# An early region of 20 graphs instead of 16, and a first table of eight expert tiles that is prepared while the last graphs are dispatched

## The chip, the cores and the metric

The kernel runs on one core of a Trainium2 chip. The metric is the device time of one execution in microseconds (us). A core has five engines that run side by side and wait for each other by semaphores: TensorE (PE; PEld are its weight loads), VectorE (DVE), ScalarE (ACT), GpSimd (POOL) and SyncE (SP), which here issues most of the transfers.

## The reference

There are 32 graphs of 256 nodes with 128 features, so 8192 tokens. Two layers follow each other, and each adds its result to x.

```python
x = x + _L0_gnn_ref(_layernorm(x), adj, W, a)       # graph attention over 256 nodes, then elu
x = x + _L0_ffn_ref(_layernorm(x), Wr, br, W1, b1, W2, b2)

# in the second layer, for the 8192 tokens xf:
topk_logits, topk_idx = jax.lax.top_k(xf @ Wr + br, 2)     # 64 experts, two for each token
gates = jax.nn.softmax(topk_logits, axis=1)
for e in range(64):
    h = jax.nn.relu(xf @ W1[e] + b1[e])                    # 128 -> 256
    out = out + combine[:, e:e + 1] * (h @ W2[e] + b2[e])  # 256 -> 128
```

## The kernel before

The kernel computes only the two chosen experts of each token. It has three stages.

**Graph stage.** A software pipeline runs over `n`, and each step of it does a different piece of work for graphs `n`, `n - 1`, ... `n - 5` (on TensorE up to `n - 7`). For a graph `g` VectorE makes the normalized rows (`normal_rows`), TensorE the router's logits, VectorE the two best experts (`tops`, `top_names`, `one_hots`), TensorE counts how many tokens each expert has had so far (`rank`), and VectorE turns that into a place for each token and choice (`own_ranks`, `places`, the last of which writes `dest`). GpSimd then scatters the rows of the graph to DRAM, with four indirect transfers for each graph (line 454), 128 in all. Each row goes to the place of its expert.

**Two regions.** The rows go to `early_rows` for the graphs below `MID` (16) and to `late_rows` for the others. In each region each expert has a piece of its own, and tiles of 128 rows are cut from it. What an expert has left in the early region after its last full tile, fewer than 128 rows, is copied in front of its piece of the late region. That is 64 transfers from DRAM to DRAM (`copy_left`, lines 365 to 369), which SyncE issues in loops of eight with the last two parts of the experts' weights between them. They can begin when the rows of the first `MID` graphs have landed.

**Plan.** 192 tiles of 128 rows hold all tokens. Which expert a tile belongs to (`tile_e`) and where its rows begin (`tile_r`) is computed on the chip. The part for the early region is worked out during the graph stage (`half_counts`, `half_rest`, `early_edges`, `early_tiles`), the part for the late region after the last graph, in a chain that goes to and fro between VectorE and TensorE. TensorE computes unused products meanwhile (`hold_clock`, line 1162, 8 + 11 + 26 of them, set by `GAP_WARM`).

**Tile loop.** 24 turns of 8 tiles. For each tile SyncE loads 128 rows (lines 395 and 401; the place is read from `tile_r`), TensorE transposes them (line 1182), VectorE copies the result and the expert's weights and biases (lines 950 to 958), TensorE multiplies by the first weights (1189), ScalarE applies relu (596), TensorE multiplies by the second weights (1207, 1209), VectorE copies the result (986), and GpSimd scatters it to DRAM (462). The names `xin`, `yout` and `ydest` are buffers, of which the tile loop has four, four and eight; before, `xin` and `yout` lie in `tok`, the buffer from which the graphs' rows are scattered. `words_of` (line 262) reads words of a table into registers of an engine. In the first turn the three tiles `0`, `1`, `2` are prepared ahead (`AHEAD = 3`).

**End.** Eight loads bring the results back in, and VectorE and ScalarE sum them with the gates and write `x` out.

Each engine carries out its instructions in the order in which they are written, so a wait holds up all that follows on that engine. On SyncE the order is: weights and pads by count of graphs, copies, loads of the tiles.

Of the kernel before, what the change touches and what calls it, by code (L numbers as in the profile page):

```python
# [9 lines left out]
P = 128  # L10
NG, NN, D = 32, 256, 128
# [6 lines left out]
HALF = T // 2  # L18
PAD_A, PAD_B = P, 2 * P
REG_A, REG_B = HALF + PAD_A, HALF + PAD_B  # L20
MID = NG // 2
# [20 lines left out]
COPY_TURNS = 3  # L42
TURNS = TILES // UN
AHEAD = 3
NB = 4
# [3 lines left out]
def build(nc, x, adj, W, a, Wr, br, W1, b1, W2, b2, out):  # L49
# [12 lines left out]
    with ctx:  # L62
# [15 lines left out]
        def early(*shape, dt=F32, parts=P):  # L78
# [7 lines left out]
            if len(shape) == 3:  # L86
# [4 lines left out]
        h = [early(GT, HE + 2) for _ in range(NH)]  # L91
        score = [early(GT, NN) for _ in range(2)]
        pT = [early(GT, NN) for _ in range(2)]
# [3 lines left out]
        pad = early(ROW)  # L97
        b1_sb = early(HID, parts=NE)
        centre = early(P)
        ones1 = early(P, parts=1)  # L100
        starts_a = early(NE, parts=1)
        starts_b = early(NE, parts=1)
# [46 lines left out]
        dest = [sb(f"dest{i}", [P, GT * TOPK], U32) for i in range(2 * NR)]  # L149
# [13 lines left out]
        wide = sb("wide", [P, 2 * (P + WB + HC * P)])  # L163
# [7 lines left out]
        xin = [tok[:, i, :] for i in range(NB)]  # L171
        res_v = w1b[:, :, :].rearrange("p e w -> p (e w)")[:, 0:TOPK * NT * D]\
            .rearrange("p (t k d) -> p t k d", k=TOPK, t=NT)
        XIN_ROWS, YOUT_ROWS = range(NB // GT), range(NB // GT, 2 * NB // GT)
        yout = [tok[:, NB + i, 0:D] for i in range(NB)]
        ydest = [dest[(i + NR) % UN][:, 0:1] for i in range(UN)]
        xT = [wide[:, i * P:(i + 1) * P] for i in range(2)]
        wbuf = [wide[:, 2 * P + i * HID:2 * P + (i + 1) * HID] for i in range(2)]
        bias = [sb(f"bias{i}", [P, WC]) for i in range(NB)]
        hT = [wide[:, 2 * (P + HID) + i * HC * P:2 * (P + HID) + (i + 1) * HC * P]  # L180
              .rearrange("p (c n) -> p c n", c=HC) for i in range(2)]
# [10 lines left out]
        ps_early = bank[6][0:NE, 256:257]  # L192
        ps_wm = bank[6][:, 128:256]
# [38 lines left out]
        table_r, table_e = sem("table_r"), sem("table_e")  # L232
        gate_sub, gate_exp, gate_add, gate_rec, gates = (
# [85 lines left out]
        def _(sp):  # L319
# [31 lines left out]
            for q in range(len(W1_AT)):  # L351
# [4 lines left out]
            sp.wait_ge(o_done, PADS_B_AT)  # L356
            load_pads(pads_b)
# [13 lines left out]
            turn_of = 0  # L371
            for q in range(len(W1_AT), W_PARTS):
                copy_left(turn_of, turn_of + COPY_TURNS)
                turn_of += COPY_TURNS
                sp.wait_ge(b1_done, 1)
                load_w1(q)
                load_w2(q)
            copy_left(turn_of, NE // UN)

            def dispatched(slots):  # L380
                for i in slots:
                    sp.wait_ge(scattered[i], GT * TOPK * 16 * NG // NR)

            dispatched(XIN_ROWS)
            sp.wait_ge(table_r, 1)

            def load(u, first, last):
                row = words_of(mybir.EngineType.SP, tile_r[0:1, bass.ds(u * UN, UN)], NE * (REG_A + REG_B) - P)
                counts = counts_of(sp, u)
                for k in range(UN):  # L390
                    r = row[k]
                    if not first or k >= NB:
                        wait_tile(sp, ydest_done, counts, k - NB, apart=True)
# [218 lines left out]
        def _(dve):  # L612
# [158 lines left out]
            def tops(g):  # L771
                dve.wait_ge(lg_done, g + 1)
                if g == EARLY_PLAN:
                    early_edges()
# [460 lines left out]
```

## Time and profile before

| | us |
|---|---|
| median of 3 runs | 500.05 (498.86 to 500.96) |
| the profiled execution: its time | 500.47 |
| the profiled execution: its span | 498.5 |
| first dispatch on GpSimd starts | 34.77 |
| last dispatch on GpSimd starts | 201.90 |
| first scatter of an expert's result starts | 210.15 |
| last scatter of an expert's result starts | 460.80 |

The profile's times count from the start of the span. The profiled execution took 0.42 us more than the median. What stands in the table tells the stages apart: the graph stage and the dispatch up to some 203 us, the tile loop up to some 463 us, and the sums after it.

### The profile page before, as it was taken

The numbers are of one execution on the slowest core, as the hardware profiler recorded it, in microseconds if no ns is written. First come the engines' busy times: TensorE is split into PE (matmuls) and PEld (weight loads), VectorE is DVE, ScalarE is ACT, GpSimd is POOL, SyncE is SP. The second block draws the span as 40 slices with busy tenths as digits, with TensorE's granted clock in tenths as the row PEclk, the third lists the DMA queues.
The fourth block names the chain that finished last, engine by engine and source line by source line (L and its number), as shares of the span: only waits on it lengthen the run. The fifth ranks groups of instructions, "written<-read, shape, count | busy, mean of one in ns | idle before, by whom it ended". The sixth has DMA issues, their size and how long they took to land.

```text
span 498.5 us, 14443 instructions
## 1 busy us (share of the span) xinstructions
PE 404.1 (81%) x3412; PEld 368.6 (74%) x3413; DVE 391.6 (79%) x2057; ACT 296.1 (59%) x934; POOL 318.6 (64%) x345
## 2 busy tenths in 40 slices
PE   6799999997989866899998999889989899995000
PEld 5688888887878744788888888888878888885000
DVE  6699999999999975377767777677767677774497
ACT  3899999897989930144544444445545444442491
POOL 1017777776767777377777777777677777777000
PEclk9999999999999975899999999999999999999555
DMA  6899997895448485334433333333333333220798
GB/s 214 256 225 282 337 324 238 227 238 128 115 119 255 111 239 146 75 97 104 104 96 88 93 103 93 93 80 96 93 88 95 78 90 66 59 56 7 307 393 311
DMA packets 92150, 77.49 MB, mean 155 GB/s; under 512 B 11337, under 2 KB 85850, under 8 KB 91090
## 3 DMA queue, kind: packets, MB, share of 16 engines
q1 hardware_dynamic: 81186, 59.66, 45.8%
q0 software_dynamic: 10240, 17.09, 10.6%
q10 hardware_dynamic: 688, 0.33, 0.2%
q8 instruction: 14, 0.23, 0.2%
q14 instruction: 22, 0.18, 0.1%
HBM read 47.12 MB, written 38.40 MB: 172 GB/s over the span
## 4 chain that ended last, share of the span: by engine, by line
DVE 40%; issue 22%; DMA 14%; DVEq 7%; PE 7%; POOL 4%; ACT 2%; POOLq 1%; SPq 1%; ACTq 0%
DMA expert_results<-tok,dest 11%; DVEq L262 6%; POOL expert_results L462 4%; DVE scratch L704 4%; DVE tok L766 3%; DVE scratch L782 3%; DVE x_all L1003 3%; DVE scratch L717 3%; DVE stats L730 3%; DVE scratch L685 2%; DVE x_all L724 2%; DVE scratch L794 2%; DVE dest L800 2%; DVE scratch L776 2%; DVE tok L986 2%
## 5 line engine op out<-in xcount | busy, mean ns | idle before, releaser
L462 POOL DMA_INDIRECT expert_results<-tok,dest x192 | 190.1, 990 | 68.9 <-issue 55.1
L596 ACT ACTIVATE wide<-bank,bias 128x128 f32<-128x128 f32 x384 | 120.3, 364 | 139.3 <-PE bank L1189 138.8
L1189 PE MATMUL bank<-wide 128*128 128x128 f32 x768 | 120.4, 279 | 18.9 <-DVE wide L958 18.9
L1207 PE MATMUL bank<-w,wide 128*128 x768 | 120.3, 280 | 3.0 <-issue 0.7
L1189 PEld LDWEIGHTS bank<-wide 128*128 128x128 f32 x768 | 101.3, 192 | 25.1 <-DVE wide L958 25.0
L1207 PEld LDWEIGHTS bank<-w,wide 128*128 128x128 f32 x768 | 101.7, 193 | 8.4 <-issue 8.4
L454 POOL DMA_INDIRECT early_rows<-tok,dest x64 | 63.2, 988 | 51.2 <-DVE dest L800 32.0
L454 POOL DMA_INDIRECT late_rows<-tok,dest x64 | 63.2, 987 | 22.5 <-issue 18.3
L986 DVE COPY tok<-bank 128x128 f32<-128x128 f32 x192 | 55.3, 288 | 20.6 <-DMA expert_results<-tok,dest 18.9
L950 DVE COPY wide<-bank 128x128 f32<-128x128 f32 x192 | 54.9, 286 | 20.0 <-PE bank L1182 14.0
L953 DVE SCALAR_TENSOR_TENSOR dest<-tok,cole 128x1 uint32<-128x1 f32 x192 | 40.5, 211 | 31.1 <-issue 31.1
L958 DVE COPY wide<-w1b 128x256 f32 x192 | 64.9, 338 | 0.0
L1182 PE MATMUL bank<-ident,tok 128*128 128x128 f32 x192 | 52.8, 275 | 1.4 <-DMA tok<-early_rows 1.3
L1209 PE MATMUL bank<-ident,bias 128*128 128x128 f32 x192 | 52.5, 274 | 0.0
L957 DVE COPY bias<-w1b 128x3 f32 x192 | 42.3, 220 | 0.0
L1054 PE MATMUL bank<-scratch 128*128 128x130 f32 x256 | 35.8, 283 | 3.4 <-ACT scratch L522 2.5
L1036 PEld LDWEIGHTS bank<-ident,scratch 128*128 128x128 f32 x256 | 33.5, 191 | 1.3
L1054 PEld LDWEIGHTS bank<-scratch 128*128 128x128 f32 x256 | 31.1, 191 | 4.3 <-ACT scratch L522 3.2
L1036 PE MATMUL bank<-ident,scratch 128*128 128x128 f32 x256 | 33.7, 274 | 0.0
L515 ACT ACTIVATE scratch<-scratch,negmax 128x256 f32<-128x256 f32 x64 | 29.3, 518 | 0.6 <-DVE negmax L704 0.6
L1182 PEld LDWEIGHTS bank<-ident,tok 128*128 128x128 f32 x192 | 27.6, 144 | 2.1 <-DMA tok<-early_rows 2.1
L607 ACT ACTIVATE w1b<-w1b,gate 128x128 f32<-128x128 f32 x64 | 19.5, 388 | 14.0 <-DMA w1b<-expert_results 13.8
(175 smaller groups left out, 713.6 us busy)
## 6 DMA issues: line engine op xcount, KB each, us to landing
tok<-late_rows SPq DMA_DIRECT2D x130, 66.0 KB
w1b<-L_ffn_W SPq DMA_DIRECT2D x8, 1024.0 KB
w<-L_ffn_W SPq DMA_DIRECT2D x16, 512.0 KB
w1b<-expert_results SPq DMA_DIRECT2D x8, 1024.0 KB, 11.7
early_rows<-scratch SPq DMA_DIRECT2D x1, 4224.0 KB, 22.3
late_rows<-scratch SPq DMA_DIRECT2D x1, 4224.0 KB, 26.6
late_rows<-early_rows SPq DMA_DIRECT2D x64, 66.0 KB
out<-x_all SPq DMA_DIRECT2D x8, 512.0 KB, 8.7
```

The costliest lines, as they stand in the source:

```text
L454: pool.indirect_dma_start(out=xs_a if g < MID else xs_b, out_offset=bass.IndirectOffsetOnAxis(ap=dest[q][:, TOPK * i + k:TOPK * i + k + 1] ...
L462: pool.indirect_dma_start(out=ys, out_offset=bass.IndirectOffsetOnAxis(ap=ydest[k], axis=0), in_=yout[k % NB], in_offset=None, bounds_chec ...
L596: ins = nc.scalar.activation(hT[q][:, c, :], f_h[q][:, c, :], ACT.Relu, bias=bias[k % NB][:, c:c + 1])
L950: nc.vector.tensor_copy(xT[k % 2], f_xT[k % 2])
L958: nc.vector.tensor_copy(wbuf[k % 2], w1b[:, bass.ds(e, 1), 0:HID]).then_inc(fed[k % NB], 1)
L986: nc.vector.tensor_copy(yout[k % NB], f_y[k % NB]).then_inc(y_done[k % NB], 1)
L1036: ins = mm(ps_z[:, i, j * P:(j + 1) * P], h[g % NH][:, j, 3 + D:4 + D].to_broadcast([P, P]), ident[:, :], **more)
L1054: ins = mm(ps_o[:, i, :], pT[g % 2][:, j, i * P:(i + 1) * P], h[g % NH][:, j, 0:HE], start=(j == 0), stop=(j == GT - 1))
L1182: nc.tensor.transpose(f_xT[k % 2], xin[k % NB][:, 0:D], ident[:, :]).then_inc(x_turned[k % NB], 1)
L1189: ins = mm(f_h[q][:, c, :], wbuf[q][:, c * P:(c + 1) * P], xT[q], start=True, stop=True)
L1207: mm(f_y[k % NB], hT[k % 2][:, c, :], w2[:, bass.ds(e[k], 1), c, :], start=(c == 0), stop=False)
L1209: mm(f_y[k % NB], bias[k % NB][:, HC:WC].to_broadcast([P, P]), ident[:, :], is_transpose=True, start=False, stop=True).then_inc(y_ps[k % N ...
```

## The change

It does five things.

1. `MID` is 20, so the early region holds the rows of 20 graphs, and the copies wait for 20 graphs. All eight parts of the weights are issued by the count of graphs, ahead of the copies, and the pads of the late region one graph earlier. `half_counts` stands earlier in its step, `half_rest` is split, and its second part (`early_counts`) and the tiles of the early region (`early_tiles`) are computed at graphs 24 to 28.
2. With graph 29 a first table is made of the first 16 tiles, all of which lie in the early region. From it SyncE loads the first eight tiles, right behind the copies, with no choice between regions.
3. Tiles 0, 1 and 2 are prepared during and just after the last dispatches: `to_turn` of tiles 0 and 1 stands ahead of the last graph's `rank` on TensorE, `ready(0)` ahead of the last graph's `own_ranks` on VectorE, and `ready(1)` and `ready(2)` inside the chain of the plan. The buffers of the tile loop move to space that is free by then, so that they no longer wait for the dispatches.
4. The unused products are 2 + 4 instead of 8 + 11 + 26.
5. The copies are written out, 64 of them with a fixed destination, and the source places are read 16 words at a time (4 reads) instead of 8 (8 reads). `rank` no longer waits for `tail_done`; GpSimd waits for it instead.

```diff
-MID = NG // 2
+MID = 20
-EARLY_PLAN = MID + 4
-GAP_WARM = (8, 11, 26)
+EARLY_COUNTS, EARLY_PLAN, EARLY_TABLE = 28, 27, 29
+GAP_WARM = (2, 4)
-W1_AT, W2_AT, PADS_B_AT = (1, 3, 6, 8, 11, 13), (2, 5, 7, 10, 12, 15), MID
+W1_AT, W2_AT = (1, 3, 6, 8, 11, 13, 16, 18), (2, 5, 7, 10, 12, 14, 17, 19)
+PADS_B_AT, PADS_B_PART = 15, 6
...
-            def copy_left(first, stop):
-                with sp.Fori(first, stop, 1) as v:
-                    source = words_of(mybir.EngineType.SP, left_src[0:1, bass.ds(v * UN, UN)], NE * REG_A - P)
-                    for k in range(UN):
-                        sp.dma_start(xs_b[bass.ds(v * (UN * REG_B) + k * REG_B + PAD_B - P, P), :],
-                                     xs_a[bass.ds(source[k], P), :]).then_inc(copied, 16)
...
-            dispatched(XIN_ROWS)
-            sp.wait_ge(table_r, 1)
+            for v in range(NE // LEFT_WORDS):
+                first = v * LEFT_WORDS
+                source = words_of(mybir.EngineType.SP, left_src[0:1, first:first + LEFT_WORDS], NE * REG_A - P)
+                for k in range(LEFT_WORDS):
+                    to = (first + k) * REG_B + PAD_B - P
+                    sp.dma_start(xs_b[to:to + P, :], xs_a[bass.ds(source[k], P), :]).then_inc(copied, 16)
+
+            sp.wait_ge(first_r, 1)
...
+                if n == NG + 3:
+                    dve.wait_ge(first_e, 1)
+                    dve.wait_ge(w1_in, 16 * W_PARTS)
+                    start = words_of(mybir.EngineType.DVE, tile_e0[0:1, 0:UN + AHEAD], NE - 1)
...
+                if n - 4 == MID:
+                    half_counts()
+                if n == NG + 3:
+                    ready(0)
                 if live(n - 2):
                     x1_stats(n - 2)
                 if live(n - 3):
                     normal_rows(n - 3)
-                if n - 4 == MID:
-                    half_counts()
+                if n == EARLY_COUNTS:
+                    early_counts()
```

How the instructions stand, SyncE, the end of the copies and the first loads, before (`late_rows` and `early_rows` are the regions, `tok` holds `xin`):

```order
L368 DMA late_rows<-early_rows 16x1056
L365 REGISTER_ALU
L365 COMPARE_AND_BRANCH
L262 TENSOR_LOAD tile_r [waits table_r,scattered1,scattered0]
L394 COMPARE_AND_BRANCH
L395 ISA
L395 DMA tok<-early_rows 128x132
```

And in the changed kernel (`scratch` holds `xin` there, and `tile_r` is the first table):

```order
L386 ISA
L386 DMA late_rows<-early_rows 16x1056
L277 TENSOR_LOAD tile_r [waits first_r]
L401 ISA
L401 DMA scratch<-early_rows 128x132
...
L401 ISA [waits ydest_done0,wa_done]
L401 DMA scratch<-early_rows 128x132
```

The first loads now stand behind the copies and the first table alone; the waits for the full table and for the dispatches have moved behind the eighth load.

TensorE, from the last graph's logits (the 128x64 products) to the first tile's second product, before:

```order
L1075 MATMUL bank<-scratch 128x64 x2
L1080 MATMUL bank<-scratch 128x128 [waits ranks_done,hot_done,tail_done]
...
L1080 MATMUL bank<-scratch 128x128 [waits dest_done]
...
L1162 MATMUL bank<-ident,before 128x256 x8
L1166 MATMUL bank<-late_b,upto_e 64x1 [waits plan]
...
L1162 MATMUL bank<-ident,before 128x256 x11
L1170 MATMUL bank<-wide,partb 1x192 [waits hots_done]
...
L1162 MATMUL bank<-ident,before 128x256 x26
L262 TENSOR_LOAD tile_e [waits w2_in,table_e]
L1182 MATMUL bank<-ident,tok 128x128 [waits xin_in0]
...
L1189 MATMUL bank<-wide 128x128 [waits fed0]
```

And in the changed kernel (1155 is a tile's transpose, 1162 its first product, 1209 the unused products, 1108 the counting):

```order
L1103 MATMUL bank<-scratch 128x64 x2
L1155 MATMUL bank<-ident,scratch 128x128 [waits xin_in0]
L1155 MATMUL bank<-ident,scratch 128x128 [waits xin_in1]
L277 TENSOR_LOAD tile_e [waits w2_in,first_e]
L1108 MATMUL bank<-scratch 128x128 [waits ranks_done,hot_done]
...
L1162 MATMUL bank<-scratch 128x128 [waits fed0]
...
L1155 MATMUL bank<-ident,scratch 128x128 [waits xin_in2]
L1108 MATMUL bank<-scratch 128x128 [waits dest_done]
...
L1209 MATMUL bank<-ident,before 128x256 x2
...
L1217 MATMUL bank<-wide,partb 1x192 [waits hots_done]
...
L1162 MATMUL bank<-scratch 128x128 [waits fed1]
...
L1238 ISA [waits hid_done0]
```

Three transposes, one first product and the read of the table have moved from behind the plan to ahead of it, two of the transposes and the read to ahead of the last graph's counting.

## Rows read from the trace of the kernel before

**Rows 1.** The page: span, and TensorE's granted clock in 40 slices

```profile
span 498.5 us, 14443 instructions
...
PEclk9999999999999975899999999999999999999555
```

**Rows 2.** The page's costliest groups: the results' scatter

```profile
L462 POOL DMA_INDIRECT expert_results<-tok,dest x192 | 190.1, 990 | 68.9 <-issue 55.1
```

**Rows 3.** Timeline of GpSimd: start, duration, what, idle time before and its releaser

```profile
201.90 0.96 POOL L454 DMA_INDIRECT late_rows<-tok,dest  x1 [0.30 <-issue]
210.15 1.00 POOL L462 DMA_INDIRECT expert_results<-tok,dest  x1 [7.30 <-DVE tok L986]
212.19 0.99 POOL L462 DMA_INDIRECT expert_results<-tok,dest  x1 [1.04 <-DVE tok L986]
222.06 0.98 POOL L462 DMA_INDIRECT expert_results<-tok,dest  x1 [1.15 <-DVE tok L986]
...
460.80 0.98 POOL L462 DMA_INDIRECT expert_results<-tok,dest  x1 [0.30 <-issue]
```

**Rows 4.** The same timeline, where dispatches waited for VectorE

```profile
118.27 0.96 POOL L454 DMA_INDIRECT late_rows<-tok,dest  x1 [1.08 <-DVE dest L800]
...
124.49 0.96 POOL L454 DMA_INDIRECT late_rows<-tok,dest  x1 [1.47 <-DVE dest L800]
...
141.34 0.96 POOL L454 DMA_INDIRECT late_rows<-tok,dest  x1 [1.37 <-DVE dest L800]
```

**Rows 5.** Timeline of VectorE around graph 16 (MID)

```profile
117.11 0.42 DVE L794 TENSOR_TENSOR scratch<-scratch,bank 128x256 f32<-128x256 bf16 x1 [1.03 <-PE bank L1096]
117.91 0.17 DVE L816 CAST scratch<-scratch 1x64 int32<-1x64 f32 x1
118.92 0.59 DVE L717 SCALAR_TENSOR_TENSOR scratch<-bank,rden,scratch 128x128 f32<-128x128 f32 x2
```

**Rows 6.** Timeline of SyncE: copies (L368) and first loads (L395)

```profile
122.86 24.23 SPq L368 DMA_DIRECT2D late_rows<-early_rows  x24
...
193.10 6.02 SPq L368 DMA_DIRECT2D late_rows<-early_rows  x8
202.39 3.52 SPq L395 DMA_DIRECT2D tok<-early_rows  x5
```

**Rows 7.** Durations in ns (min/median/max) of single lines' issues and table reads

```profile
L368 SPq DMA_DIRECT2D late_rows<-early_rows x64: 520/521/1867, 122.9 to 198.6; - x64
L395 SPq DMA_DIRECT2D tok<-early_rows x62: 328/333/373, 202.4 to 448.9; - x62
L262 SPq TENSOR_LOAD <-scratch x8: 1684/1849/2087, 120.5 to 191.1; - x8
L262 DVEq TENSOR_LOAD <-tile_e x24: 626/1291/1625, 201.8 to 447.6; - x24
```

**Rows 8.** Timeline of all engines from the last graph to the first result

```profile
191.81 0.36 DVE L776 MAX8 scratch<-bank 128x8 f32<-128x64 f32 x2 [2.01 <-PE bank L1075]
194.56 0.42 DVE L800 TENSOR_REDUCE dest<-scratch 128x4 uint32<-128x256 f32 x1
198.55 0.41 DVE L936 SCALAR_TENSOR_TENSOR wide<-tnum,row_of,wide 64x192 f32<-64x192 bf16 x1
200.62 0.49 PE L1174 MATMUL bank<-wide,onecol 64*1 64x192 f32 x2
204.33 0.33 PE L1182 MATMUL bank<-ident,tok 128*128 128x128 f32 x1 [0.28 <-DMA tok<-early_rows]
207.62 1.06 PE L1207 MATMUL bank<-w,wide 128*128 x4
209.00 0.29 DVE L986 COPY tok<-bank 128x128 f32<-128x128 f32 x1 [0.35 <-PE bank L1209]
```

**Rows 9.** Windows: span, busy PE (x), PEld, DVE, ACT, POOL, clock, DMA share, GB/s

```profile
190.00:200.00 10.00, 7.30 (x42) 4.93 (x43) 4.40 (x22) 0.63 (x3) 7.56 (x9) 0.50 0.47 125
205.00:210.00 5.00, 4.07 (x23) 3.84 (x24) 2.65 (x16) 1.47 (x5) 0.00 (x0) 0.73 0.34 79
```

More of the change, by code:

```diff
@@ L41 @@
 UN = 8
-COPY_TURNS = 3
+LEFT_WORDS = 16
 TURNS = TILES // UN
 AHEAD = 3
+assert TOPK * MID * NN - NE * (P - 1) > (UN + AHEAD - 1) * P
 NB = 4
@@ L91, in build @@
         h = [early(GT, HE + 2) for _ in range(NH)]
+        score_at = used[0]
         score = [early(GT, NN) for _ in range(2)]
+        pT_at = used[0]
         pT = [early(GT, NN) for _ in range(2)]
@@ L97, in build @@
         pad = early(ROW)
+        b1_at = used[0]
         b1_sb = early(HID, parts=NE)
@@ L101, in build @@
         starts_a = early(NE, parts=1)
+        starts_b_at = used[0]
         starts_b = early(NE, parts=1)
@@ L148, in build @@
         colb = sb("colb", [P, NE], BF16)
-        dest = [sb(f"dest{i}", [P, GT * TOPK], U32) for i in range(2 * NR)]
+        dest = [sb(f"dest{i}", [P, GT * TOPK], U32) for i in range(NR)]
         gate = sb("gate", [P, TOPK, NT])
@@ L350, in _ @@
             load_pads(pads_a)
-            for q in range(len(W1_AT)):
+            for q in range(W_PARTS):
+                if q == PADS_B_PART:
+                    sp.wait_ge(o_done, PADS_B_AT)
+                    load_pads(pads_b)
+                    sp.wait_ge(b1_done, 1)
                 sp.wait_ge(o_done, W1_AT[q])
@@ L403, in load @@
                 if first:
-                    dispatched(YOUT_ROWS)
+                    for i in range(NR):
+                        sp.wait_ge(scattered[i], GT * TOPK * 16 * NG // NR)
                     sp.wait_ge(copied, 16 * NE)
+                    sp.wait_ge(table_r, 1)
             turns(sp, load)
@@ L854, in early_tiles, with turned, weights, first_tiles @@
                                                op0=ALU.add, op1=ALU.mult).then_inc(half_plan, 1)
+            def turned(k):
+                nc.vector.tensor_copy(xT[k % 2], f_xT[k % 2])
+            def weights(e, k):
+                nc.vector.scalar_tensor_tensor(
+                    out=ydest[k % UN], in0=xin[k % NB][:, D + 1:D + 2], scalar=cole[:, bass.ds(e, 1)],
+                    in1=xin[k % NB][:, D:D + 1], op0=ALU.not_equal, op1=ALU.add).then_inc(ydest_done[k % NB], 1)
+                nc.vector.tensor_copy(bias[k % NB][:, :], w1b[:, bass.ds(e, 1), HID:WB])
+                nc.vector.tensor_copy(wbuf[k % 2], w1b[:, bass.ds(e, 1), 0:HID]).then_inc(fed[k % NB], 1)
+            def first_tiles():
+                nc.vector.tensor_scalar(tile_r0[:, :], ps_first[:, FIRST:2 * FIRST], float(P), None, ALU.mult)\
+                    .then_inc(first_r, 1)
+                nc.vector.tensor_copy(tile_e0[:, :], ps_first[:, 0:FIRST]).then_inc(first_e, 1)
+            def ready(k):
+                dve.wait_ge(x_turned[k], 1)
+                turned(k)
+                weights(start[k], k)
             for n in range(NG + 6):
@@ L986, in turn @@
                     nc.vector.tensor_copy(yout[k % NB], f_y[k % NB]).then_inc(y_done[k % NB], 1)
-            for i in YOUT_ROWS:
-                dve.wait_ge(scattered[i], GT * TOPK * 16 * NG // NR)
+                if first:
+                    dve.wait_ge(table_e, 1)
             turns(dve, turn)
@@ L1124, in route_setup, with to_turn, hidden @@
                 mm(ps_rank, ones1, starts_a[:, None, :].to_broadcast([1, GT, NE]), start=True, stop=True)
+            def to_turn(dma_counts, k):
+                wait_tile(pe, xin_in, dma_counts, k)
+                nc.tensor.transpose(f_xT[k % 2], xin[k % NB][:, 0:D], ident[:, :]).then_inc(x_turned[k % NB], 1)
+            def hidden(counts, k):
+                q = k % 2
+                wait_tile(pe, fed, counts, k)
+                for c in range(HC):
+                    ins = mm(f_h[q][:, c, :], wbuf[q][:, c * P:(c + 1) * P], xT[q], start=True, stop=True)
+                ins.then_inc(hid_ps[k % NB], 1)
             for n in range(NG + 7):
@@ L1210, in turn @@
                        is_transpose=True, start=False, stop=True).then_inc(y_ps[k % NB], 1)
-            for k in range(3):
-                if k == 2:
-                    hidden(lambda group: 1, 0)
-                to_turn(lambda group: 16, k)
+                if first:
+                    pe.wait_ge(table_e, 1)
             turns(pe, turn)
```

134 lines of the change are left out of this document (60 added, 74 removed).

## The prediction

> **What bounds the kernel now.** I read first the page, then the timeline of GpSimd from end to end, then the timelines of SyncE, VectorE and TensorE around the place where the dispatches end. The page [rows 1] shows a span of 498.5 us, and TensorE's granted clock at full for most of it, with a dip in the middle; it does not say what bounds the kernel. GpSimd's timeline does. In the tile loop it scatters a result, pauses 0.30 us, and scatters the next: 192 scatters of 0.99 us mean, and 55.1 us of the idle time between them is "issue", so it waited for nobody [rows 2]. From the first scatter at 210.15 to the last at 460.80 are 191 intervals in 250.65 us, 1.31 each [rows 3]. So whatever comes later in the loop than GpSimd costs nothing, and what starts the first scatter earlier moves the whole loop. Ahead of the loop GpSimd is idle for 7.30 us, from its last dispatch (201.90 + 0.96 = 202.86) to 210.15, then for 1.04 and 1.15 us at the second and the ninth tile [rows 3], against 0.30 when it waits for nothing. That sums to 7.0 + 0.74 + 0.85 = 8.6 us, the most that can be won without earlier dispatches. The reader is to see in [rows 3] that the releaser of all three is VectorE's copy of a result (L986), the last link of a chain that begins with the last graph.
>
> That chain stands in [rows 8]. The last place is written at 194.56 + 0.42 = 194.98. VectorE finishes its part of the plan at 198.55 + 0.41 = 198.96, TensorE the table at 200.62 + 0.49 = 201.11. Only then do the loads of tiles begin, at 202.39 [rows 6]; the first transpose is at 204.33, the first result's copy at 209.00, and the scatter 0.86 us behind the end of that copy.
>
> **The change part by part.** I make the sum against the profiled execution (500.47 us, span 498.5); the median of the runs shown is 0.42 us lower.
>
> *Tiles 0 to 2 prepared ahead.* Behind the table stand, before, 26 unused products, a table read on two engines, a load, and the preparation of a tile: from 201.11 to 209.00 are 7.9 us [rows 8]. After, behind the table, TensorE has left the first product of tile 1, one transpose, and the second product of tile 0 with its bias. A second product took 1.06 us at the lower clock [rows 8], a first product has as many multiplications of that size, and a transpose and the bias together I put at 0.8, the 0.33 of a transpose [rows 8] twice with something for the lower clock. That is 2.9 us, so 5.0 us are saved. What was removed is done earlier, beside the last dispatches, where VectorE waited 2.01 us for TensorE [rows 8]: the read of eleven words (1.29 us median, 1.63 at the first, [rows 7]) goes into such a wait, and costs nothing; without this cover it would cost its whole time.
>
> *The plan's chain.* TensorE's first product of tile 0 (1.06) and a transpose (0.4) now stand ahead of the last counting, of which the shorter run of unused products gives back about 0.8; VectorE has two preparations, some 0.7 us each, inside the chain, where it waits for TensorE anyway. I take +0.4. Before, TensorE was late for the table because it was busy with 11 unused products; the four take 0.9 less. Net -0.5 us.
>
> *The last graph's place.* TensorE reads eight words of the table ahead of the last `rank`, and carries out two transposes. I take +0.2 us on the last place. GpSimd's dispatches end today 7.9 us behind it (202.86), of which four dispatches are 5.1; the rest is work piled up, and the changed kernel's pile does not decide, since its first result would be there at about 204.8, later than the last dispatch in either case.
>
> *The middle of the graph stage.* At graph 16 VectorE waited 1.03 us for TensorE (L794), because `half_counts` came late, then did `half_rest` from 117.91 to 118.92 [rows 5]. GpSimd's waits there and at the early plan are 1.08, 1.47 and 1.37 [rows 4]. After, `half_counts` stands ahead of about 1 us of other work, so the 1.0 goes. Against it: the split leaves two chains of small dependent operations with less between them (+0.4), and a first table with two products and two copies (+0.6). Zero, within 1 us either way.
>
> *The weights issued earlier* fall into a time when the transfers are less used than before; the issue costs SyncE nothing, since it waits there for counts of graphs. Its price lies in the landing of dispatches, bounded below as a rival.
>
> Sum: 5.0 + 0.5 - 0.2 = 5.3 us; the first scatter at 204.8. The two small stalls stay as they are. 500.47 - 5.3 = 495.2; against the median 494.8. I predict 494.8 us.
>
> **The unknown: when the copies end.** All this holds only if SyncE gets to the first loads in time, for they stand behind 64 copies, and both TensorE and VectorE now wait for tiles 0 and 1 ahead of the last graph's place. TensorE wants the first tile at about 192.2 (behind the logits that VectorE takes at 191.81), a load needs 1.9 us (202.39 to 204.33, [rows 6, 8]), and with a table read and the second load the last copy must be issued by about 188.5. They begin later than before: the dispatches of graph 16 began at 118.27 and the copies at 122.86, 4.6 us later [rows 4, 6]. Graph 20's began at 141.34 [rows 4], which less some 3 us of stalls that go or move is 138.3; so 142.9, and up to 1.5 more for a longer read: 144. Then come 64 copies and three more reads. A read of 8 words from this buffer took 1.85 us median [rows 7]; of 16 words between 1.85 (only a start is paid for) and 3.7 (paid by the word): three cost 5.6 to 11. The Trainium skill, "DMA: Bandwidth & Descriptors", in its section "Latency and other measured facts", calls about 0.6 us the floor of such a read and tells to spread it over more work; by it the change's four reads instead of eight win, and the low end is right, though the 1.85 of the row is three times that floor. A copy took 0.79 us from one to the next (eight in 6.02, the last 0.52, [rows 6]), 0.52 of it the issue itself. After, its destination is fixed. No row shows a transfer from DRAM to DRAM with one place from a register. The nearest is the load of a tile, with one such place, at 0.33 [rows 7]. So a copy takes 0.5 to 0.79. I take 0.55, nearer to the load, since one computed address is all that is left. Then the copies end at 144 + 8 + 35 = 187, 1.5 us ahead of the deadline. At the ends of both costs it is 142.9 + 5.6 + 32 = 180.5 and 144 + 11 + 50.5 = 205.5.
>
> **The rivals.**
> *A: the copies are late (slower).* If an issue from DRAM to DRAM stays at 0.52 us, a copy takes 0.7 to 0.79, and they end at 197 to 205. Then the last graph's places wait behind the first load: each us behind 188.5 is a us later for all. The break-even lies where the 5.3 us are used up, at copies that end at 194. At 197 the kernel takes 500.05 + 3.2 = 503, at 205.5 it would be 512. For it: 0.52 is constant over 64 copies, in a queue that is mostly empty. Against it: the same engine's loads have 0.33, of eight times as many pieces.
> *B: something else eats a part (faster by little, or no change).* TensorE's clock: from 190 to 200 it was 0.50 of full, that is 1.2 GHz, after the graph stage's work thinned out; from 205 to 210 it was 0.73 on the mean [rows 9], and the second scatter came 2.04 us behind the first instead of 1.29 [rows 3]. With 6 unused products instead of 45 the clock may rise only after three or four tiles; each such tile costs the 0.75 us of that second scatter, together up to 3 us. The Trainium skill, "TensorE: Matmul & The Clock Gate", Part 1, says that the clock follows how busy the engine has been; by it this change, which takes away work that kept TensorE busy, pays just there. Or VectorE waits in `normal_rows` for the landing of dispatches four graphs back, which four more megabytes of weights delay: 1 to 3 us. Either gives 496 to 499.
> *C: more than I expect.* The stalls at the second and ninth tile go too (0.74 + 0.85), and the last place comes 1 us earlier: 494.8 - 2.6 = 492.2.
> *D: the change does nothing,* as the loop is bound by GpSimd. Against it: [rows 3] has the idle time ahead of the loop, which no engine but VectorE ends. I give it no chance of its own.
>
> **How the numbers follow.** Forecast 0.60 (493 to 497), A 0.17, B 0.17, C 0.06. 0.5% (2.5 us) is about what a measurement of this kernel can tell from no change. The forecast, C and a third of B are faster: 0.71. Within it are most of B and the mild end of A: 0.14. Slower is the rest of A: 0.15. The range reaches from 491.8, which takes in C, to 500.5, which takes in B and the mild end of A, and leaves out some 0.17. The likeliest case's own range is 493 to 497.
>
> **What would show it.** In the changed kernel's profile: the first scatter of a result at 204 to 206, the idle time ahead of it 2 to 5 us; SyncE's copies 0.5 to 0.6 us apart, the last by 188; VectorE's last place at 194 to 196, with no wait for a transfer ahead of it; no idle time above 0.5 us of GpSimd around graph 16. The prediction is wrong if the copies end behind 190 (A), if result scatters stand 2 us apart for more than two tiles (B), or if dispatches in the first 140 us wait for VectorE.

## The result, and the profile after

The changed kernel takes 508.66 us in the median of four runs (505.8 to 508.9), the kernel before, on the same chip, 499.46 (497.08 to 500.96). The ratio is 1.017, with a 95% interval of 1.0137 to 1.0203: it is slower by 1.7% (the interval lies wholly above 1), where I had forecast 494.8 us and given slower 0.15. The time lies outside my range too (491.8 to 500.5). The profiled execution took 508.49 us, its span 506.7.

The forecast's own checks say where to look: the first scatter of a result, the wait ahead of it, and SyncE's copies. GpSimd's timeline after, where [rows 3] has the same of before (start, duration, what the row is, idle time ahead of it and what ended it):

```profile
197.00 0.96 POOL L463 DMA_INDIRECT late_rows<-tok,dest  x1 [0.30 <-issue]
210.24 0.96 POOL L463 DMA_INDIRECT late_rows<-tok,dest  x1 [12.29 <-DVE dest L811]
...
214.22 0.96 POOL L463 DMA_INDIRECT late_rows<-tok,dest  x1 [0.30 <-issue]
218.24 1.00 POOL L471 DMA_INDIRECT expert_results<-scratch  x1 [3.06 <-DVE scratch L1010]
```

The first result leaves at 218.24, not at 204.8, and 8.1 us behind [rows 3]. But the idle time has moved: only 3.06 us of it stand ahead of the first result, against 7.30 before, and 12.29 us stand ahead of the last graph's first dispatch, which waits for VectorE's `places` of graph 31. That wait has no counterpart in [rows 3]. SyncE's timeline, and below it TensorE's and VectorE's, say what was late:

```profile
144.96 58.45 SPq L386 DMA_DIRECT2D late_rows<-early_rows  x64
204.17 12.75 SPq L401 DMA_DIRECT2D scratch<-early_rows  x8
```

```profile
206.00 0.48 PE L1155 MATMUL bank<-ident,scratch 128*128 128x128 f32 x1 [13.09 <-DMA scratch<-early_rows]
206.51 0.29 DVE L871 COPY scratch<-bank 128x128 f32<-128x128 f32 x1 [12.21 <-PE bank L1155]
...
209.04 0.42 DVE L811 TENSOR_REDUCE dest<-scratch 128x4 uint32<-128x256 f32 x1
```

Read them from the top: SyncE issues the 64 copies from 144.96 to 203.41, and only then the load of tile 0, at 204.17. TensorE, whose queue has the transpose of tile 0 ahead of the last graph's `rank`, stands for 13.09 us; VectorE, whose queue has `ready(0)` ahead of the last graph's ranks, for 12.21. The last place is written at 209.04, where [rows 8] has it at 194.56. The chain that ended last is made of the same pieces (start, duration, what):

```profile
188.30 3.59 SPq L277
192.06 0.51 SPq L386
...
202.90 0.51 SPq L386
203.47 0.53 SPq L277
204.17 0.38 SPq L401
204.73 1.89 DMA scratch<-early_rows
206.67 0.47 PE bank L1155
```

L277 is SyncE's read of row numbers, L386 a copy. Both are long. By source line (ns least, median, most; first and last start; count):

```profile
L277 SPq TENSOR_LOAD <-scratch x4: 3512/3595/3638, 141.1 to 188.3; - x4
...
L386 SPq FUSED_REGOPS  x64: 37/37/51, 144.8 to 202.8; - x64
...
L386 SPq DMA_DIRECT2D late_rows<-early_rows x64: 512/513/1525, 145.0 to 202.9; - x64
```

With 0.513 us for the issue, as [rows 7] had it with 0.521 while both places came from registers, the fixed destination has saved next to nothing there; and sixteen words took 3.6 us where [rows 7] had 1.85 for eight. TensorE's granted clock was at half speed (1.2 GHz) from some 180 to 219 us: 0.50 in each stretch of 5 us from 180 to 215. The kernel before had 0.50 from 180 to 200 as well, but then 0.95 from 200 to 205 and 0.73 from 205 to 210 [rows 9]. The stretches (us busy of PE, PEld, DVE, ACT and POOL with their counts, granted clock, share and rate of transfers), after:

```profile
175.00:180.00 5.00, 3.42 (x28) 2.54 (x26) 4.86 (x25) 2.56 (x8) 3.78 (x5) 0.89 0.34 82
205.00:210.00 5.00, 3.20 (x20) 2.51 (x21) 1.71 (x7) 0.32 (x2) 0.00 (x0) 0.50 0.26 68
215.00:220.00 5.00, 5.00 (x26) 5.00 (x25) 2.16 (x11) 1.25 (x4) 1.18 (x2) 0.52 0.14 36
```

and before:

```profile
200.00:205.00 5.00, 4.37 (x33) 2.99 (x31) 0.91 (x4) 0.00 (x0) 2.25 (x3) 0.95 0.32 76
```

**Theory A.** The copies on SyncE end at 203.4 us instead of 187. They hold the loads of tiles 0 and 1, these hold TensorE's and VectorE's queues, and so the last graph. Each us by which the copies end behind some 188.5 us is a us of the kernel. **Theory B.** What costs the time is TensorE's half clock, which the missing unused products leave low, together with tiles that land late.

### The profile page after: what moved, and what is told of

It reads as the page before. It is cut to its first block, busy times and chain, and to the rows that moved or that the text cites. A ratio compares the mean times of both kernels' runs of the same rounds, so it can differ in the third digit from the quotient of the medians.

```text
span 506.7 us, 14317 instructions
## 1 busy us (share of the span) xinstructions
PE 404.3 (80%) x3376; PEld 367.5 (73%) x3377; DVE 392.3 (77%) x2059; ACT 296.0 (58%) x934; POOL 317.2 (63%) x345
## 4 chain that ended last, share of the span: by engine, by line
issue 27%; POOL 17%; DVE 15%; DMA 15%; SPq 11%; DVEq 7%; PE 5%; ACT 2%; POOLq 1%; ACTq 0%
POOL early_rows L463 12%; DMA expert_results<-scratch 12%; SPq L386 8%; DVEq L277 6%; POOL expert_results L471 4%; DVE x_all L1027 3%; SPq L277 3%; DVE scratch L1010 2%; DVE scratch L879 1%; PE bank L1162 1%; DVE scratch L874 1%; DVE bias L878 1%; DVE scratch L871 1%; DMA a_sb<-L_gnn_a 1%; DMA w1b<-expert_results 1%
## 5 line engine op out<-in xcount | busy, mean ns | idle before, releaser
L471 POOL DMA_INDIRECT expert_results<-scratch x192 | 189.7, 988 | 65.1 <-issue 55.6
L605 ACT ACTIVATE scratch<-bank,bias 128x128 f32<-128x128 f32 x384 | 120.3, 364 | 133.8 <-PE bank L1162 132.3
L1162 PE MATMUL bank<-scratch 128*128 128x128 f32 x768 | 121.8, 282 | 19.2 <-DVE scratch L879 19.2
L1238 PE MATMUL bank<-w,scratch 128*128 x768 | 120.3, 280 | 3.1 <-issue 0.5
L1162 PEld LDWEIGHTS bank<-scratch 128*128 128x128 f32 x768 | 102.5, 194 | 25.8 <-DVE scratch L879 25.0
L1238 PEld LDWEIGHTS bank<-w,scratch 128*128 128x128 f32 x768 | 101.7, 193 | 8.2 <-issue 8.2
L871 DVE COPY scratch<-bank 128x128 f32<-128x128 f32 x192 | 55.1, 287 | 28.8 <-PE bank L1155 23.4
L1010 DVE COPY scratch<-bank 128x128 f32<-128x128 f32 x192 | 55.4, 289 | 20.5 <-DMA expert_results<-scratch 18.1
L874 DVE SCALAR_TENSOR_TENSOR scratch<-scratch,cole 128x1 uint32<-128x1 f32 x192 | 40.6, 212 | 31.1 <-issue 31.1
L1155 PE MATMUL bank<-ident,scratch 128*128 128x128 f32 x192 | 53.4, 278 | 13.3 <-DMA scratch<-early_rows 13.3
L879 DVE COPY scratch<-w1b 128x256 f32 x192 | 63.2, 329 | 0.0
L1078 PEld LDWEIGHTS bank<-scratch 128*128 128x128 f32 x256 | 31.1, 191 | 4.4 <-ACT scratch L531 3.2
L1060 PE MATMUL bank<-ident,scratch 128*128 128x128 f32 x256 | 33.8, 275 | 0.0
```

The costliest lines, as they stand in the source:

```text
L471: pool.indirect_dma_start(out=ys, out_offset=bass.IndirectOffsetOnAxis(ap=ydest[k], axis=0), in_=yout[k % NB], in_offset=None, bounds_chec ...
L605: ins = nc.scalar.activation(hT[q][:, c, :], f_h[q][:, c, :], ACT.Relu, bias=bias[k % NB][:, c:c + 1])
L871: nc.vector.tensor_copy(xT[k % 2], f_xT[k % 2])
L879: nc.vector.tensor_copy(wbuf[k % 2], w1b[:, bass.ds(e, 1), 0:HID]).then_inc(fed[k % NB], 1)
L1010: nc.vector.tensor_copy(yout[k % NB], f_y[k % NB]).then_inc(y_done[k % NB], 1)
L1060: ins = mm(ps_z[:, i, j * P:(j + 1) * P], h[g % NH][:, j, 3 + D:4 + D].to_broadcast([P, P]), ident[:, :], **more)
```

## The experiments

All are edits of the changed kernel, apart from one of the kernel before. Each ratio is to runs of the kernel before on the same chip (its medians there: 500.68, 498.72 and 498.6 us in the three sets).

### Two causes inside the copies, taken away one by one

Row numbers in a tensor of their own:

```diff
-        left_src = early(NE, dt=I32, parts=1)
+        left_src = sb("left_src", [1, NE], I32)[:, :]
```

> The changed kernel with one edit: the 64 numbers of rows that SyncE reads for the copies lie in a tensor of their own, instead of at word 4766 of the scratch tensor. Reads of eight words of a table that has its own tensor took 0.526 us on SyncE, reads of eight of these words 1.85 us and of sixteen 3.6 us. Theory A (the copies on SyncE end at 203.4 us and hold back the loads of tiles 0 and 1, every us of it at 1:1): four reads of 1.05 to 1.3 us, copies end 9.2 to 10.2 us earlier, at about 193.7, 498.5 us in all (497.5 to 500). If the reads stay at 3.6 us (their length alone counts), 508.5. Theory B (TensorE at the half clock from 180 us on, and tiles that land late, cost the time): the reads may fall, but the kernel stays above 505.

Measured: 497.9 us, ratio 0.9939 (0.9916 to 0.9962). SyncE's timeline in this kernel, and its reads by source line:

```profile
142.90 50.89 SPq L386 DMA_DIRECT2D late_rows<-early_rows  x64
194.54 13.04 SPq L401 DMA_DIRECT2D scratch<-early_rows  x8
```

```profile
L277 SPq TENSOR_LOAD <-tile_r x24: 521/526/547, 193.8 to 438.5; - x24
L277 SPq TENSOR_LOAD <-left_src x4: 1039/1082/1247, 141.5 to 180.3; - x4
```

The reads fell from 3.6 to 1.08 us, the copies end at 193.79, 9.6 us earlier, and the first result leaves at 208.91, 9.3 us earlier. One line turns the changed kernel from 1.7% slower to 0.6% faster. Theory A had the size right, B is refuted in its strong form: the clock was 0.50 up to 205 us here too.

Is it the tensor or the place in it? `left_src` had begun at word 4766 of the scratch tensor:

```diff
+        early(2)
         left_src = early(NE, dt=I32, parts=1)
```

> The changed kernel with the row numbers still in the scratch tensor, but two words further on: they begin at word 4768, a multiple of eight words, instead of 4766. If it is the place within 32 bytes that made a read of sixteen words 3.6 us, it falls to 1.08 us as in a tensor of their own, the copies end at about 193.8 and the kernel takes 498 us (497 to 499.5). If it is the large tensor, the read stays at 3.6 us and the kernel at 508.5.

Measured: 497.75 us, ratio 0.9977 (0.9956 to 0.9998). The source line that reads:

```profile
L278 SPq TENSOR_LOAD <-scratch x4: 972/1092/1215, 142.6 to 181.8; - x4
```

It is the place: two words further on in the same tensor, the same read takes 1.09 us instead of 3.6. (The edit moves the later buffers of that tensor by two words as well; the read itself is what the row shows.) Its ratio is less good than that of the tensor of its own, though the intervals touch.

The other suspect is the issue, 0.513 us where a tile's load takes 0.33 [rows 7]. Its shape was changed:

```diff
-    sp.dma_start(xs_b[to:to + P, :], xs_a[bass.ds(source[k], P), :])
+    sp.dma_start(xs_b[to:to + P, 0:D + 2], xs_a[bass.ds(source[k], P), 0:D + 2])
...
```

> The changed kernel, each copy taking 130 of the 132 words of a row (the last two hold nothing that is used; loads from the late region also leave them out). The piece is no longer one run of 67,584 bytes on both sides, so a copy is 128 pieces of 520 bytes instead of 16 of 4,224. If the shape sets SyncE's 0.513 us for a copy's issue, it falls to that of a tile's load (128 pieces, 0.333): 64 by 0.18, copies end 11.5 us earlier, at 192, and by theory A the kernel takes 497 us. If it is DRAM on both sides that costs, it stays at 0.51 us and the time at 508.5.

Measured: 506.37 us, ratio 1.0128 (1.0081 to 1.0174). The copy is moved in pieces of 520 bytes, and the time of its issue is

```profile
L386 SPq DMA_DIRECT2D late_rows<-early_rows x64: 514/515/1583, 144.2 to 201.3; - x64
```

So the shape does not set it. What stays is that both ends lie in DRAM; I have no run with another kind of destination under the same loop, so that is what remains and not what was shown. The copies ended 1.6 us earlier, and the first result came 1.35 us earlier (216.89).

And the part of the change that was meant to make copies cheap, undone:

```diff
-            for v in range(NE // LEFT_WORDS):
-...
+            with sp.Fori(0, NE // UN, 1) as v:
+                source = words_of(mybir.EngineType.SP, left_src[0:1, bass.ds(v * UN, UN)], NE * REG_A - P)
+                for k in range(UN):
+                    sp.dma_start(xs_b[bass.ds(v * (UN * REG_B) + k * REG_B + PAD_B - P, P), :],
+                                 xs_a[bass.ds(source[k], P), :]).then_inc(copied, 16)
```

> The changed kernel with one part undone: the 64 copies are again a loop over eight at a time with both addresses in registers, eight reads of eight words (still 20 graphs, tables ahead). A copy then takes 0.783 us instead of 0.708, reads 8 by 1.85 instead of 4 by 3.6: 64 by 0.075 and 0.4, 5.2 us more, copies end at 208.5. Theory A (1:1 behind the deadline): 513.5 us (512.5 to 515). Theory B: no change, 508.5.

Measured: 517.64 us, ratio 1.0369 (1.0325 to 1.0414), 4 us more than expected.

```profile
142.04 70.48 SPq L384 DMA_DIRECT2D late_rows<-early_rows  x64
```

The copies end at 212.5, not at 208.5. From the start of the first read to the end of the last copy are 72.7 us (139.84 to 212.53), so 9.1 us for a turn of eight, where my 0.783 and 1.85 give 8.1; in the changed kernel the same stretch is 62.3 us (141.13 to 203.41). Between the last issue of a turn and the first of the next are 2.97 to 3.18 us, where the pitch of a copy and a read of 1.83 make 2.6, so the loop's own steps took some 0.5 us a turn. Three of the 64 issues were longer than 0.6 us, 2.2 us together, and the other copies inside a turn lie 0.80 us apart on the mean, not 0.783. So writing them out is worth 10 us of SyncE, not 5; it did pay, only less than moving the loads behind them cost.

### The same slow copies, out of the way

16 graphs in the early region instead of 20, so that the same copies begin earlier:

```diff
-MID = 20
+MID = 16
-assert TOPK * MID * NN - NE * (P - 1) > (UN + AHEAD - 1) * P
```

> The changed kernel with 16 graphs in the early region instead of 20 (the assertion on the worst case is dropped; these inputs fill the first eleven tiles all the same). Reads and copies cost what they did, 58.4 us together, but begin some 20 us earlier, at 123 to 125, and end at 182 to 184. Theory A: the copies are out of the way, the first result is scattered at 204 to 206 instead of 218.2, and the kernel takes 495 us (493.5 to 497). Theory B: the weights and the clock are as they were, so it stays within 3 us of the changed kernel, above 505.

Measured: 494.97 us, ratio 0.9893 (0.9861 to 0.9926). The reads are still 3.5 us each, the 64 copies still 58.1 us. SyncE's timeline and GpSimd's first result:

```profile
128.28 58.12 SPq L385 DMA_DIRECT2D late_rows<-early_rows  x64
187.15 17.62 SPq L400 DMA_DIRECT2D scratch<-early_rows  x8
```

```profile
206.09 0.99 POOL L470 DMA_INDIRECT expert_results<-scratch  x1 [1.75 <-DVE scratch L1009]
```

The copies end at 186.4, later than the 182 to 184 of the expectation. The first read began at 124.44, as expected, but the 58.4 us that I had added counts from the first copy and leaves the first read of 3.6 us out. The end is still early enough.

> Both edits: the row numbers in a tensor of their own and 16 graphs in the early region. Copies end at about 173. Theory A with its deadline of 188.5 us: nothing more is gained than with 16 graphs alone, 495 us, within 0.7 us of it. If it is clearly below it, the deadline lies earlier than 188.5 or the reads delay something else.

Measured: 495.26 us, ratio 0.9882 (0.9859 to 0.9906), copies from 126.07 to 175.87, first result at 206.32. Ten more us of SyncE's time bring nothing: the deadline lies behind 186.4.

Then the reverse: copies as late as in the changed kernel, loads of tiles 0 to 3 ahead of the last sixteen.

```diff
             for v in range(NE // LEFT_WORDS):
+                if v == NE // LEFT_WORDS - 1:
+                    sp.wait_ge(first_r, 1)
+                    row = words_of(mybir.EngineType.SP, tile_r0[0:1, 0:NB], NE * REG_A - P)
+                    for k in range(NB):
+                        sp.dma_start(xin[k], xs_a[bass.ds(row[k], P), :]).then_inc(xin_in[k], 16)
...
```

> The changed kernel with the copies as slow and as late as they are, but the loads of tiles 0 to 3 are issued ahead of the last sixteen copies (at about 190 us instead of 204.2). Copies end at about 205.5, and the loads of tiles 4 to 7 follow at 206.5. Theory A (what the copies hold is the loads of tiles 0 and 1, and through TensorE's and VectorE's queues the last graph's places): the last places are taken at about 198.5 instead of 209.5, the first result is scattered at 204 to 206, tile 4 comes some 4 us late behind it, 498 us (495 to 501). If the copies' traffic or the table were the matter instead of the loads behind them: no gain, 508.

Measured: 500.0 us, ratio 0.9991 (0.9975 to 1.0007).

SyncE's timeline and GpSimd's:

```profile
188.08 2.19 SPq L386 DMA_DIRECT2D scratch<-early_rows  x4
194.21 10.99 SPq L391 DMA_DIRECT2D late_rows<-early_rows  x16
205.80 2.05 SPq L404 DMA_DIRECT2D scratch<-early_rows  x4
```

```profile
204.06 0.99 POOL L474 DMA_INDIRECT expert_results<-scratch  x1 [1.80 <-DVE scratch L1013]
210.52 0.99 POOL L474 DMA_INDIRECT expert_results<-scratch  x1 [5.47 <-DVE scratch L1013]
```

The first result leaves at 204.06, 14.2 us earlier than in the changed kernel, with copies that end even later (205.2). So it is the loads behind the copies, not the copies' traffic. The second result shows the price of the half measure: tiles 4 to 7 are loaded at 205.80. TensorE has the transpose of tile 4 ahead of the second product of tile 1 and stands for its load, and GpSimd waits 5.47 us:

```profile
207.72 0.48 PE L1158 MATMUL bank<-ident,scratch 128*128 128x128 f32 x1 [4.06 <-DMA scratch<-early_rows]
```

Both cures at once, with the 20 graphs of the change:

> 20 graphs in the early region as in the changed kernel, row numbers in a tensor of their own, and the loads of tiles 0 to 3 ahead of the last sixteen copies. Loads at about 183, copies end at about 196, loads of tiles 4 to 7 right behind. By theory A both costs are then gone with no other change: first result at 204.5 to 206, 495 us (494 to 496.5), like 16 graphs. With the loads between alone it was 500.0, with the tensor alone 497.9; if it stays above 497, twenty graphs cost something besides the copies.

Measured: 494.54 us, ratio 0.9921 (0.9894 to 0.9947). Loads at 181.93, copies end at 196.5, first result at 203.51. Twenty graphs cost nothing besides the copies that could be measured: the kernels with 16 graphs take 494.1 to 495.3 us.

### The clock

16 graphs again, with more of the unused products:

```diff
-GAP_WARM = (2, 4)
+GAP_WARM = (8, 11)
```

> 16 graphs in the early region (copies out of the way, 495.0 us) and the unused products of the kernel before: 8 and 11 instead of 2 and 4 around the sum. In that kernel TensorE stays at the half clock until about 205 us, waits 0.44 and 0.49 us for VectorE ahead of the sum and the table's products, and the last table product ends at 202.4, the first result is scattered at 206.1, 0.8 us behind what the last dispatch (ends 204.3) allows. Thirteen more products of 0.23 us are 3.0 us less the 0.9 of idle time. Theory A (they stand on TensorE ahead of tile 0): first result 1 to 2 us later, 496 to 497 us. Theory B (the clock is what counts, the products bring it up by about 201, as in the kernel before): first result at 205 or earlier, 493.5 to 494.5.

Measured: 495.55 us, ratio 0.9908 (0.9871 to 0.9944). The two kernels' stretches, with 2 and 4 products:

```profile
200.00:205.00 5.00, 4.51 (x20) 3.08 (x20) 2.80 (x14) 0.62 (x2) 3.43 (x4) 0.52 0.28 77
205.00:210.00 5.00, 5.00 (x48) 5.00 (x47) 4.24 (x22) 2.68 (x9) 3.00 (x4) 1.00 0.33 79
```

With 8 and 11:

```profile
200.00:205.00 5.00, 5.00 (x44) 4.24 (x42) 4.00 (x20) 1.63 (x6) 3.65 (x4) 1.00 0.33 93
205.00:210.00 5.00, 4.47 (x41) 4.28 (x39) 3.66 (x21) 2.28 (x8) 3.78 (x5) 1.00 0.34 97
```

The products do bring the clock from 0.52 to 1.00 between 200 and 205, and the first result from 206.09 to 204.27, 0.65 us behind the last dispatch (GpSimd's own bound). Of these 1.8 us, 1.1 are the shorter wait behind the last dispatch (0.65 instead of 1.75) and 0.7 are a last dispatch that began earlier. The time did not show it, so both were measured again side by side.

> 16 graphs in the early region, nothing else, once more and in more rounds, beside the next: 495.0 us by its first measurement, a ratio of 0.989.

> 16 graphs in the early region with 8 and 11 unused products, once more beside the one above. Its trace had the first result 1.8 us earlier (204.3 instead of 206.1), its times 0.6 us later in the median, both within the other's spread. Theory B (the half clock costs the start of the expert stage up to 1.8 us): ratio 0.0025 to 0.0035 lower than with 2 and 4. If what is gained at the first result is given back later in the stage: no difference within 0.0015.

Measured: 494.11 us with 2 and 4 products, ratio 0.9928 (0.9898 to 0.9959), and 493.54 with 8 and 11, 0.9897 (0.9869 to 0.9926). Once the one is better by 0.0015 and once the other by 0.0031, with overlapping intervals. In the traces of this pair the first results leave at 204.66 and 204.06, closer together than before. What the products gain at the first result is given back in the tile loop, in both pairs of traces: from the first result to the last are 249.30 us with 2 and 4 products and 252.80 with 8 and 11, and in the second pair 249.51 and 250.57, so that the last result leaves 1.7 and 0.5 us later with more products. These are single executions. Theory B is right about the clock; its effect on the time cannot be told from none here, and which number of products is better stays open.

### The kernel before, with its row numbers moved

The edit is that of the first experiment.

> The kernel before with the row numbers in a tensor of their own: eight reads of 0.53 us instead of 1.85, so its copies end 10.6 us earlier (at about 188.5 instead of 199.1), the clearest part of what the changed kernel lacks. Theory A: the loads of the kernel before wait for its table, which SyncE reads at 201.6, behind the copies anyway, so nothing is gained: 500 us, within 0.5%. If it falls to 497 or less, the copies held the kernel before too.

Measured: 497.36 us, ratio 0.9965 (0.994 to 0.999). It is faster by a third of a per cent, which I had not expected, though it stays within the half per cent. The copies end at 188.1 instead of 199.1. The reads fell here too:

```profile
L262 SPq TENSOR_LOAD <-left_src x8: 522/601/741, 118.8 to 181.3; - x8
```

The loads begin at 202.36 as before (202.39, [rows 6]), so it isn't their place in the queue. What differs is behind them, in the timeline and in the stretch from 205 to 210:

```profile
205.07 0.33 PE L1182 MATMUL bank<-ident,tok 128*128 128x128 f32 x1 [0.48 <-DMA tok<-early_rows]
...
208.97 0.99 POOL L462 DMA_INDIRECT expert_results<-tok,dest  x1 [4.54 <-DVE tok L986]
```

```profile
205.00:210.00 5.00, 4.92 (x39) 4.50 (x40) 4.14 (x25) 2.50 (x8) 0.99 (x1) 1.00 0.38 96
```

In the kernel before tile 1 was turned at 205.70, after a wait of 1.04 us for its load, and the clock was 0.73 from 205 to 210 [rows 9]; here it is turned 0.6 us earlier and the clock stays at 1.00, and the first result leaves 1.2 us ahead of [rows 3]. Whether tile 1 lands earlier because no copy is left in the transfer queues, or by chance in this one execution, was not tried.

### What all traces say together

| kernel | copies end | tile 0 loaded behind them | first result | behind the copies' end | time, us |
|---|---|---|---|---|---|
| copies in a loop | 212.5 | yes | 227.48 | 15.0 | 517.6 |
| the changed kernel | 203.4 | yes | 218.24 | 14.8 | 508.7 |
| narrow copies | 201.8 | yes | 216.89 | 15.1 | 506.4 |
| two words on | 194.3 | yes | 207.77 | 13.5 | 497.8 |
| own tensor | 193.8 | yes | 208.91 | 15.1 | 497.9 |
| 16 graphs | 186.4 | yes | 206.09 | 19.7 | 495.0 |
| 16 graphs, own tensor | 175.9 | yes | 206.32 | 30.5 | 495.3 |
| loads between | 205.2 | no | 204.06 (second 210.52) | | 500.0 |
| loads between, own tensor | 196.5 | no | 203.51 | | 494.5 |

The first results of four of the five late kernels follow the end of the copies by 15.0 us, within 0.2; the first result of the fifth (two words on) by 13.5. In all of these, as in those with 16 graphs and 2 and 4 products, 8.8 to 8.9 us pass from the last place written to the first result, except in the fifth, where it is 7.0 us; there the clock was 0.66 from 200 to 205 us, where that of the own tensor had 0.50. That is the plainest sight of what the half clock costs in this stretch, and the time hardly shows it (the profiled executions took 497.84 and 498.16 us, on two chips). With 16 graphs and 2 and 4 products, so with copies that end by 186.4, the first result is at 204.7 to 206.3 whatever the copies do. That line and the one of 15.0 us cross at 189.7 to 191.3; with the 203.5 and 204.1 us of the two kernels of 20 graphs with loads between, they cross at 188.5 to 189.1.

## Why the prediction was wrong, step by step

**What bounds the kernel** was right: the start of GpSimd's results sets the time. In the changed kernel it moved by 218.24 - 210.15 = 8.1 us, and the profiled time by 508.49 - 500.47 = 8.0.

**Tiles prepared ahead** was right in its size. From the last place written to the first result were 210.15 - 194.98 = 15.2 us before; in the changed kernel they are 218.24 - 209.46 = 8.8, where my sum had some 9.7. With the copies out of the way the kernel takes 494.1 to 495.3 us, in three kernels and four measurements; by their ratios (0.9882 to 0.9928) and the 500.05 us that I started from, 494.1 to 496.4, against my 494.8 for this case. That the total agrees so closely is in part luck: with 16 graphs the last place was written at 195.9 to 197.5, not at the 195.2 of my sum, and the small stalls, which were to stay as they are, changed from trace to trace (ahead of the second result 0.30 to 1.15 us of idle time, against 1.04 before). With both cures and 20 graphs the last place was written at 194.64 and the first result left at 203.51, 1.3 us ahead of my 204.8.

**The deadline for the copies**, 188.5 us with 1:1 behind it, was right or up to 3 us early, by which of the crossings above one takes, and the slope was right: the first result stays 15.0 us behind the copies' end, within 0.2, in four of the five late kernels.

**The step that failed is "I take 0.55, nearer to the load, since one computed address is all that is left",** and with it the read of sixteen words. The end of the copies was to be 144 + 8 + 35 = 187. It was 145.0 + 10.7 + 47.7 = 203.4. Of the 16.4 us between them 1.0 is the start, 2.7 the three reads, and 12.7 the copies: (58.45 - 10.7) / 64 is 0.746 us for each. Most issues begin 0.697 us behind the last, 0.513 of issue and 0.184 of register steps and gaps, and four of the 64 issues were longer than 0.6, 2.2 us more. With those steps my 0.55 leaves 0.37 for the issue itself, and that is what was wrong. The row of a copy [rows 7] and that of a load [rows 7] differed in the number of computed addresses, in the place of the destination and in the shape, and I put the whole difference to the first. The same piece with one computed address still costs 0.513, and with the load's number of pieces 0.515. A neighbour's row is a bound, and the value should have stayed at the row of the very operation until something spoke for less.

The read came out at the upper of my two ends (3.7, paid by the word), but what made both sizes long is a thing that neither end had: the place. In [rows 7] the reads from the scratch tensor took 1.85 us against the 0.526 of eight words from `tile_r` in the same trace; I had noted the 1.85 as three times a floor and gone on. Nor did fewer and longer reads win: the four of sixteen words took 14.3 us together, the eight of eight words in the kernel before 14.8. The Trainium skill, "DMA: Bandwidth & Descriptors", section "Latency and other measured facts", gives about 0.6 us as the floor of such a read; for eight words that begin on a multiple of eight this case's traces agree (0.52 to 0.60 us), for the misplaced ones they have 1.85, and the measurement decides. The excess over a floor that the forecast itself names is a question, not a constant.

**The rivals.** A is what happened, at 0.17: its own rule gives 494.8 + (203.4 - 188.5) = 509.7, measured 508.7. That 0.17 was too little: what spoke for it was a row of the operation itself, what spoke against it a row of another operation. Nor was that row constant over the 64 copies, as the rival had it: seven of them were above 0.6 us, up to the 1.867 that [rows 7] shows, 4.5 us more together, which no end of my sum held. B was right about the clock (0.50 until 215), but the results did not stand 2 us apart for more than two tiles: the second came 2.14 us behind the first, the third 1.50 behind that, the fourth 1.28. Its price was at most what two kernels could not tell apart. C did not show: in the changed kernel the idle time ahead of the second and the ninth result was 1.15 and 1.34 us, against 1.04 and 1.15 before.

**The middle of the graph stage** was to be zero, within 1 us. The dispatch to compare is the last one of graph 30, which the late tiles do not touch: it began at 197.00 us, against 196.84 before. Inside this zero, the three waits for VectorE of 1.08 to 1.47 us [rows 4] are gone, with no idle time above 0.73 us between the first dispatch and this one, but the first dispatch began 2.0 us later (36.76 against 34.77). Single executions differ by more than what is asked here: in the seven traces with 20 graphs this dispatch began at 195.6 to 198.5. No experiment took this part by itself.

## What to carry to other kernels

Work that is moved ahead in time takes its place in queues that were slack there: before putting a load behind N issues of a queue, multiply N by the pitch of these very issues in the trace (issue, register steps and gaps) and add the reads between them, not by the issue's row or by that of a cheaper neighbour, and compare with the moment at which the next engine in order stands still. Where the margin is thinner than the spread of that product (here 1.5 us against 25), put the load ahead of the long run, which costs a few lines. Here this alone took the ratio from 1.017 to 0.9991, and with the shorter reads to 0.9921. A register read that takes several times as long as another of the same size is worth a look at where its words begin.

## What the hardware showed that I had not expected

A read of sixteen words into SyncE's registers took 3.6 us when they began at word 4766 of the tensor and 1.09 us when they began two words later; eight words took 1.85 us from word 4766 and 0.60 in a tensor of their own (the kernel before without and with that edit). Why the place matters so much is not shown; two places in the tensor were tried. The one edit is worth 0.35% in the kernel before (0.9965) and 2.3% in the changed one (0.9939 against 1.017).

The issue of a copy from DRAM to DRAM took 0.513 to 0.521 us in the median, with one or two computed addresses, as 16 pieces or as 128, while a load from DRAM to the on-chip memory with one computed address takes 0.33.
